# Newton steps and application of the norms on GpSimd, turned rows evacuated by ScalarE, and a new written order

### What does this kernel compute?

```python
def _layernorm(x, axis=-1, eps=1e-05):
    m = jnp.mean(x, axis=axis, keepdims=True)
    v = jnp.var(x, axis=axis, keepdims=True)
    return (x - m) / jnp.sqrt(v + eps)
...
x = x + _L0_xattn_ref(_layernorm(x), ctx, ctx, ...)   # 16 heads of 16
x = x + _L0_ffn_ref(_layernorm(x), ...)               # 8 gated experts, all of them, weighted
x = x + _L1_xattn_ref(_layernorm(x), ctx, ...)        # two attentions of 16 heads of 32, each with an MLP, norms in between
x = x + _L1_ffn_ref(_layernorm(x), ...)               # 64 experts, top 8, at most 128 rows each, and a shared one
x = x + _L2_xattn_ref(_layernorm(x), ctx, ...)        # 16 heads of 16
x = x + _L2_ffn_ref(_layernorm(x), ...)               # 16 linear experts, top 2, and two shared
x = x + _L3_xattn_ref(_layernorm(x), ctx, ctx, ...)   # one head
x = x + _L3_ffn_ref(_layernorm(x), ...)               # gated, 768 wide
```

### Which lines change?

GpSimd becomes a follower of the written order. It takes the three Newton steps and the application of every norm in phases A and C, and the additions of biases and bases that stood beside the norms. VectorE keeps bn_stats, bn_aggr and the first guess. The copies of the turned rows out of PSUM move from VectorE to ScalarE. The scatters (sc0 to sc3) and the fetches (f0 to f3), two indirect DMAs a step, and a memset (one) become steps of the order. Both strings of digits are new. The signals are rearranged, and the loop over the 64 experts keeps its instructions.

```diff
-    "route1": ("lg ra rb rc pos pa pb0 pb1 pb2 pb3 pc given", "gu glu dn res free"),
+    "route1": ("lg ra rb rc pos pa pb0 pb1 pb2 pb3 pc given sc0 sc1 sc2 sc3", "gu glu dn res free"),
...
+            # gpsimd
+            def normalise(L, kind, name, src, dst):
+                st, mv, hv, rstd, nt = L.norm[kind]
+                hv, y, t = hv[0:TQ, 0:1], rstd[0:TQ, 0:1], nt[0:TQ, 0:1]
+                yield f"{name}c"
+                L.var_ready[kind].wait(pool)
+                for i in range(3):
+                    now(pool.tensor_scalar(t, y, y, hv, ALU.mult, ALU.mult))
+                    now(pool.tensor_scalar(y, t, 1.5, y, ALU.subtract, ALU.mult))
+                yield f"{name}d"
+                ...
+                return pool.tensor_scalar(dst, src, mv[0:TQ, 0, 0:1], rstd[0:TQ, 0:1], ALU.subtract, ALU.mult)
+
+            def own_norm(L, b, stage, n, g, beta, base):
+                now((yield from normalise(L, "tail", "n2", xo[b], x1[b])))
+                yield "n2e"
+                now(pool.tensor_tensor(x1[b], x1[b], row(g), ALU.mult))
+                L.xn_ready.by(pool.tensor_tensor(x1[b], x1[b], row(beta), ALU.add))
+                pool.wait_ge(L.xn_ready.sem, tail_count(PHASE_A, stage, n, "n2e", LAST_OF_NORM))
+                L.based.by(pool.tensor_tensor(xo[b], x1[b], row(base), ALU.add))
+                L.xn_ready.by((yield from normalise(L, "tail", "n3", x1[b], L.xn)))
+
+            def block1_tail(L, b, g):
+                L.xn_ready.by((yield from normalise(L, "tail", "n", xo[b], L.xn)))
+                now(pool.tensor_tensor(xo[b], xo[b], x1[b], ALU.add))
+                L.based.by(pool.tensor_tensor(xo[b], xo[b], row(f"g{g}b"), ALU.add))
+
+            def attn2_ahead(L, b, n):
+                ...
+                for i in range(3):
+                    now(pool.tensor_tensor(t, y, y, ALU.mult))
+                    now(pool.tensor_tensor(t, t, hv, ALU.mult))
+                    now(pool.tensor_scalar(t, t, 1.5, None, ALU.subtract))
+                    now(pool.tensor_tensor(y, y, t, ALU.mult))
+                yield "zd"
+                for j in range(KJ):
+                    ins = pool.tensor_scalar(z[:, j, :], z[:, j, :], mv[0:KP, j, 0:1], rstd[0:KP, j:j + 1], ALU.subtract, ALU.mult)
...
+            # scalar
+            def turned(L, b, affine=()):
+                yield "turn"
+                L.xT_sums.wait(act)
+                if not affine:
+                    last = nc.scalar.activation(xnT[b], L.T[:, 0:2 * TQ].rearrange("p (c t) -> p c t", c=2), ACT.Copy)
+                for dst, g, beta in affine:
+                    for c in range(2):
+                        last = nc.scalar.activation(dst[:, c, :], L.T[:, c * TQ:(c + 1) * TQ], ACT.Identity, bias=col(beta, c), scale=col(g, c))
+                L.xnT_ready.by(last)
...
             # vector
-            def normalise(L, kind, src, dst, name):
+            def variance(L, kind, src, name):
...
-                yield from inverse_std(L, kind, TQ, 1, name)
-                yield f"{name}d"
-                return v.tensor_scalar(dst, src, mv[0:TQ, 0, 0:1], rstd[0:TQ, 0:1], ALU.subtract, ALU.mult)
+                yield f"{name}b"
+                guess(L, kind, TQ, 1)
+
+            def guess(L, kind, p, n):
...
                 now(v.tensor_scalar(hv, mv[0:p, 0:n, 1], EPS, 0.5, ALU.add, ALU.mult))
-                now(v.tensor_scalar(y.bitcast(I32), hv.bitcast(I32), -0.5, MAGIC, ALU.mult, ALU.add))
-                for i in range(3):
...
+                L.var_ready[kind].by(v.tensor_scalar(y.bitcast(I32), hv.bitcast(I32), -0.5, MAGIC, ALU.mult, ALU.add))
```

More of the change, by code:

```diff
@@ L133, in before_both @@
         return [(q, stage, m, kind, "v") for m, q in upto(n - 2)]
-    if stage == "attn0" and name == "q" and n == 2:
-        return [(q, "attn1", 1, kind, "av") for q in range(s + 1)]
+    if stage == "attn0" and name == "one" and n == 2:
+        return [(q, stage, n, kind, name) for q in range(s)]
+    if stage == "route1" and name == "sc0" or stage == "xattn" and name == "f0":
+        return [(q, stage, m, kind, name[:-1] + "3") for m, q in upto(n) if (m, q) < (n, s)]
     if name == "za" and n < 2:
@@ L198, in went, with tail_count @@
         state["scores", s] = name in SCORES
+def tail_count(phase, stage, n, name, names):
+    steps = [x[1:3] + x[4:] for x in streams_of(phase)[1] if x[4] in names]
+    return steps.index((stage, n, name)) + 1
+LAST_OF_NORM = ("nd", "n1d", "n2e", "n3d")
 def state_of(phase):
@@ L227 @@
[L227 to L236, removed]
@@ L593, in _, with now @@
             pool.sem_inc(vconst, 1)
-            restart()
-            for L in lanes:
[L597 to L607, removed]
+            def now(ins):
+                pstep.by(ins)
+                pstep.wait(pool)
@@ new lines, in attn0, with attn0_tail @@
+            def attn0(L, b, n):
+                norm = yield from normalise(L, "main", "x", x[b], L.xi)
+                L.xi_ready.by(norm)
+                L.x_based.by(pool.tensor_tensor(x[b], x[b], row("bo0"), ALU.add))
+                yield "one"
+                if n == 2:
+                    L.av_sums.wait(pool, 2 * 4 + 2)
+                    ones_beside_values(L)
+            def attn0_tail(L, b, n):
+                L.xn_ready.by((yield from normalise(L, "tail", "n", x[b], L.xn)))
@@ new lines, in ffn0_tail, with attn1_tail @@
+            def ffn0_tail(L, b, n):
+                L.xn_ready.by((yield from normalise(L, "tail", "n1", x[b], xo[b])))
+                yield from own_norm(L, b, "ffn0", n, "ln1g", "ln1b", "o1b")
+            def block1_tail(L, b, g):
+                L.xn_ready.by((yield from normalise(L, "tail", "n", xo[b], L.xn)))
+                now(pool.tensor_tensor(xo[b], xo[b], x1[b], ALU.add))
+                L.based.by(pool.tensor_tensor(xo[b], xo[b], row(f"g{g}b"), ALU.add))
+            def attn1_tail(L, b, n):
+                yield from block1_tail(L, b, 1)
@@ new lines, in mlp1_tail @@
+            def mlp1_tail(L, b, n):
+                yield from own_norm(L, b, "mlp1", n, "ln2g", "ln2b", "o2b")
+            def attn2_ahead(L, b, n):
+                z = L.ctx[n % 2]
+                st, mv, hv, rstd, nt = L.norm["ahead"]
+                hv, y, t = hv[0:KP], rstd[0:KP], nt[0:KP]
+                yield "zc"
+                L.var_ready["ahead"].wait(pool)
+                for i in range(3):
[6 more added lines that the diff above has]
+                    ins = pool.tensor_scalar(z[:, j, :], z[:, j, :], mv[0:KP, j, 0:1], rstd[0:KP, j:j + 1], ALU.subtract, ALU.mult)
+                L.z_ready.by(ins)
@@ new lines, in attn2_tail, with mlp2_tail @@
+            def attn2_tail(L, b, n):
+                tail = block1_tail(L, b, 2)
+                yield next(tail)
+                yield next(tail)
+                if n == 2:
+                    pool.wait_ge(xn1_stored[L.s], 16 * n)
+                yield from tail
+            def mlp2_tail(L, b, n):
+                norm = normalise(L, "tail", "n", x[b], L.xn)
+                yield next(norm)
+                yield next(norm)
+                if n:
+                    pool.wait_ge(xn1_stored[L.s], 16 * n)
+                L.xn_ready.by((yield from norm))
@@ new lines, in route1 @@
+            def route1(L, b, n):
+                for k in range(TOP1):
+                    if k % 2 == 0:
+                        yield f"sc{k // 2}"
+                    if k == 0:
+                        pool.wait_ge(tok_in, 16)
+                        L.slots_ready.wait(pool)
+                    pool.indirect_dma_start(
+                        token_d, bass.IndirectOffsetOnAxis(ap=scat_all[:, b * TOP1 + k:b * TOP1 + k + 1], axis=0),
+                        tok_all[:, b:b + 1], None, bounds_check=NSLOT - 1, oob_is_err=False).then_inc(scattered, 16)
@@ L608, in _ @@
+            for L in lanes:
+                L.xn_used = False
+            run(PHASE_A, ORDER_A, {
+                ("attn0", "main"): attn0, ("attn0", "tail"): attn0_tail, ("ffn0", "tail"): ffn0_tail, ("attn1", "tail"): attn1_tail,
+                ("mlp1", "tail"): mlp1_tail, ("attn2", "ahead"): attn2_ahead, ("attn2", "tail"): attn2_tail,
+                ("mlp2", "tail"): mlp2_tail, ("route1", "main"): route1})
             release()
@@ L625, in _, with fetch @@
                     gather(r, xidx[r])
-            def fetch(L, b):
-                for k in range(TOP1):
+            def fetch(L, b, ks):
+                for k in ks:
                     at = b * TOP1 + k
@@ L632, in fetch, with xattn, xattn_tail, norm_tail @@
                     ).then_inc(gathered[L.s], 16)
+            def xattn(L, b, n):
+                L.xi_ready.by((yield from normalise(L, "main", "x", x[b], L.xi)))
+                for k in range(0, TOP1, 2):
+                    yield f"f{k // 2}"
+                    if n + 1 < PER_LANE:
+                        if k == 0:
+                            L.y8_free.wait(pool)
```

(159 more changed lines are left out.)

118 lines of the change are left out of this document (56 added, 62 removed).

### What does the profiler show before the change?

The page is one execution under the profiler, slowest core; times in us unless marked ns, Lnnn a source line. Parts: engine busy times, 40 slices in busy tenths (PEclk is TensorE's granted clock), DMA queues, the critical chain, the costliest instruction groups (busy, mean ns, idle before and its releaser), DMA issues.

```text
span 1784.4 us, 34371 instructions
## 1 busy us (share of the span) xinstructions
PE 1489.7 (83%) x13736; PEld 1100.4 (62%) x13736; DVE 1190.7 (67%) x3547; ACT 447.9 (25%) x881; POOL 200.5 (11%) x269
## 2 busy tenths in 40 slices
PE   5789988898779689877888447999677999878999
PEld 3467766687458556656556447888545456654458
DVE  3778887788768686667546732343348787667885
ACT  2321222213332134322344101222223101232111
POOL 0000000000000000002400442333432000110000
PEclk9999998999879899978899778999879999998999
DMA  9000000000000200000000058999511000100000
GB/s 354 6 6 1 1 5 1 2 1 10 6 1 1 108 2 10 2 4 9 2 1 5 8 193 291 280 279 276 171 53 29 14 5 9 34 24 1 1 1 11
DMA packets 44121, 99.03 MB, mean 55 GB/s; under 512 B 8312, under 2 KB 24240, under 8 KB 43088
## 3 DMA queue, kind: packets, MB, share of 16 engines
q1 hardware_dynamic: 35152, 68.01, 11.5%
q0 software_dynamic: 8256, 15.84, 3.5%
q10 hardware_dynamic: 576, 13.25, 1.8%
HBM read 86.78 MB, written 10.29 MB: 54 GB/s over the span
## 4 chain that ended last, share of the span: by engine, by line
PE 53%; DVE 28%; DMA 7%; ACT 6%; issue 4%; SPq 0%; POOL 0%; PEld 0%; DVEq 0%; POOLq 0%; PEldq 0%
PE bank L653 24%; PE bank L698 4%; DVE nmaxw L1349 4%; PE bank L722 4%; ACT M L1125 3%; DMA W<-in_ed 3%; PE bank L669 3%; PE bank L734 3%; DVE M L1363 3%; DMA M<-xn,M 3%; PE bank L749 3%; PE bank L674 2%; DVE x_all L1642 1%; PE bank L718 1%; DVE nt_tail L1315 1%
## 5 line engine op out<-in xcount | busy, mean ns | idle before, releaser
L653 PEld LDWEIGHTS bank<-xnT_all,W 128*128 128x128 f32 (+1 forms) x2624 | 321.4, 197 | 37.4 <-issue 22.1
L653 PE MATMUL bank<-xnT_all,W 128*128 128x112 f32 (+1 forms) x2624 | 331.3, 283 | 9.5 <-DVE slot_all L1589 3.5
L1349 DVE TENSOR_REDUCE nmaxw<-bank 112x4 f32<-112x1500 f32 x96 | 165.2, 1721 | 140.5 <-PE bank L698 139.9
L1125 ACT ACTIVATE M<-bank 125x1344 f32<-125x1344 f32 x96 | 124.0, 1291 | 214.2 <-PE bank L722 213.2
L653 PE MATMUL bank<-W,M 128*112 128x256 f32 (+2 forms) x544 | 146.6, 393 | 14.6 <-DVE x_all L1453 7.2
L653 PE MATMUL bank<-W,xnT_all 128*112 128x512 f32 (+4 forms) x416 | 146.3, 488 | 1.5 <-DVE xnT_all L1326 1.5
L653 PE MATMUL bank<-M,W 128*96 128x128 f32 x1024 | 127.3, 279 | 6.5 <-DMA W<-in_ed 5.3
L653 PEld LDWEIGHTS bank<-M,W 128*96 128x96 f32 x1024 | 118.9, 166 | 19.5 <-DMA W<-in_ed 8.1
L605 POOL DMA_INDIRECT token<-tok_all,scat_all x64 | 60.4, 944 | 593.2 <-DVE slot_all L1589 573.4
L1612 DVE COPY M<-bank 128x256 f32<-128x256 f32 x64 | 27.2, 424 | 143.0 <-PE bank L961 143.0
L698 PE MATMUL bank<-M 32*112 32x375 f32 x768 | 94.5, 565 | 20.7 <-ACT M L1131 9.2
(11 more groups left out here) (228 smaller groups left out, 2221.5 us busy)
## 6 DMA issues: line engine op xcount, KB each, us to landing
W<-in_eg SPq DMA_DIRECT2D x64, 384.0 KB, 4.0
W<-in_ed SPq DMA_DIRECT2D x64, 192.0 KB, 5.0
y<-M SPq DMA_DIRECT2D x64, 128.0 KB, 4.7
W<-in_wc SPq DMA_DIRECT2D x1, 6672.0 KB, 29.6
W<-in_wa ACTq DMA_DIRECT2D x1, 6152.0 KB, 18.4
W<-in_wa ACTq DMA_DIRECT2D x1, 4096.0 KB, 29.8
W<-in_wb SPq DMA_DIRECT2D x1, 3584.0 KB, 11.3
cx<-in_ctxT SPq DMA_DIRECT2D x16, 187.5 KB
```

The lines of the kernel that those rows point to most:

```text
L653: last = nc.tensor.matmul(out, l, r, start=n == 0, stop=n == len(pairs) - 1)
L1125: L.probs_ready.by(nc.scalar.activation(L.PT[0:KP].rearrange("p g j t -> p g (j t)"), L.four[0:KP, :, 0:KJ * TQ], ACT.Exp))
L1349: L.nmax_ready.by(v.tensor_reduce(L.nmaxw[:, c, 16:128:32], L.four[0:TQ, :, 0:TK], AX_X, ALU.max, negate=True))
```

### What were the times without the change?

| what | value |
|---|---|
| median of 3 runs (lowest to highest) | 1790.4 us (1786.1 to 1793.4) |
| the profiled execution, its own time | 1786.2 us |
| its span | 1784.4 us |
| mean granted TensorE clock | 0.928 |
| TensorE matmul busy | 1489.7 us, 83% |
| VectorE busy | 1190.7 us, 67% |
| ScalarE busy | 447.9 us, 25% |
| GpSimd busy | 200.5 us, 11% |
| chain of waits, share of the span | TensorE 53%, VectorE 28%, DMA 7%, ScalarE 6%, issue 4% |

### Faster or slower?

The edit saved 1.7% of the run time.

The kernel after takes 1761.7 us (median of 4 runs, 1758.2 to 1763.5); the kernel before took 1791.9 us beside it (median of 4). The ratio is 0.983, with a 95% interval of 0.980 to 0.986, so the change made it 1.7% faster. The profiled execution took 1758.2 us, its span is 1756.2 us.

What follows compares the result with a forecast made beforehand. It took the fixed order to bound the kernel, with TensorE waiting for VectorE. A quarter of 225 us idle, 56 us, less some 6 us for longer norms gave 1790 - 50 = 1740 us, range 1690 to 1800.

Steps and rivals of the forecast that it cites:

- an order fixed for all engines: In the written order's stretches: neither TensorE nor VectorE alone bounds; TensorE waits for what VectorE gets to late.
- TensorE's idle time as the cap, a quarter of it won: Over four stretches, TensorE's 225.5 us idle caps the gain at the clock of before; a quarter, 56 us, is won.
- 287 us leave VectorE, and it is then far from full: Norm steps, applications, turned-row copies and bases, about 287 of VectorE's 1087 busy us, leave; TensorE alone is then the bound.
- A small GpSimd operation is about as long as VectorE's: In each norm's chain: a small GpSimd operation, 192 ns for a column, is about as long as VectorE's 159 to 218.
- The 6 us given back for longer norms: Where routing ends phase A, with TensorE at 36 of 65 us, longer norms cost some 6 us.
- The strongest way to the other side: Some 110 norms grow 2 us on GpSimd; with DMA waits, 75 us more against 40 won: about 1825; slower 0.17.
- The waits for indirect DMAs in GpSimd's queue, the other part of this way: Waits for indirect DMAs queued in GpSimd reach TensorE, within the 75 us more that includes a third of norm growth.

### Why the prediction held in direction and not in size

**The outcome.** The kernel went from 1791.9 to 1761.7 us, 1.7%, against a forecast of 1740 us from 1790 (2.8%), with 1690 to 1800 as its range. Its main cause is that norms and copies of turned rows left VectorE's queue together with an order written for that: either of the two without the other made the kernel 5% slower. The length that the norms gained on GpSimd took a large part of the win back. With the applications of the norms back on VectorE the kernel took 1791.0 us, with the copies of turned rows back on it 1807.4 us: either one alone uses up the gain of 30 us. (Both runs kept the new order, so the price of an order that no longer fits is in them. The Newton steps, the additions of bases, the DMA steps and the signals were not put back by themselves.) With one of three Newton steps left out on GpSimd, and nothing else changed but the values computed, it took 1701.0 us: of about 102 us taken off GpSimd's work, 93 us of them in 112 norms, 61 us showed.

**What bounds the kernel: an order fixed for all engines.** Right, and more so than the forecast said. The new order with the old engines took 1888.7 us and the new engines in the old order (new steps put in by a simple rule) 1894.1 us, both 5% slower than before, while both together are 1.7% faster. The order and the distribution of work have no separate shares of the gain that could be added.

**TensorE's idle time as the cap, a quarter of it won.** This step failed. TensorE was idle for 294.8 us of the span before and 291.0 us after, 3.7 us less, where 56 us were forecast. Its wait for applied norms rose from 33.4 to 80.3 us and took back nearly all of the 50.6 us that the other waits gave. The other 24.5 us of the 28.2 us by which the span shrank are TensorE's busy time, for the same 13736 matmuls. It fell by 28.5 us in phase A, where the granted clock rose from 0.92 to 0.95, and rose by 5.9 us in phase C, where it fell from 0.93 to 0.90. The forecast had counted the gain at the clock of before, and had no term for this. Over the eight kernels measured, the busy time of phase A's 9016 matmuls is the shorter the higher the clock: 865 us at 0.90, 852 and 862 at 0.92, 840 (twice) at 0.93 and 0.94, 822 and 824 at 0.95, 813 at 0.96. In phase C of the kernel after the matmul of 128 x 128 by 128 x 112 took 421 ns in the median where the clock was 0.62 (1259 to 1273 us) and 275 ns where it was 1.00 (1410 to 1460 us). So the missing term was 24.5 of the 28.2 us. That the clock did all of the 24.5 us, and what raised it, was not shown.

**287 us leave VectorE, and it is then far from full.** The amount was right: the groups that left sum to 286.8 us, and the sum of all its groups fell by 278.5 us, as those that stayed took 8.3 us more. (Its busy time, which counts overlapping records once, fell by 266 us.) That this makes TensorE alone the bound was wrong. VectorE's 28% of the chain of waits became 16%, and GpSimd came in with 15%: 500 us of chain became 544 us on the two.

**A small GpSimd operation is about as long as VectorE's.** This is the mis-sized term. The price was taken from a one-column copy of 192 ns. The two operations of a Newton step measured 361 and 305 ns against 218 and 159 on VectorE, and the application of 112 x 256, which the forecast gave no length at all, 1254 ns against 414. From its first Newton operation to its end a norm takes 3.76 us on GpSimd and took 1.75 us on VectorE. The 6 us given back for longer norms were far too few: one Newton step alone is worth 61 us. The Trainium skill, "GPSIMD Engine Reference", section 4.1 "Engine selection", puts two-input operations at about 2x slower than VectorE and one-input ones at roughly line rate; the trace agrees on the first (the addition of a base took 732 ns against 424, 1.7x). It does not on the second for a tensor_scalar with two per-partition operands, which has one tensor input and is 3.0x slower here; the measurement decides.

**The strongest way to the other side** was 0.5 us for each of the six steps, 2 us more per norm and 1825 us in the end. The length came as named, 2.0 us more per norm, but by another sum: from start to start each of the six took 0.42 us where VectorE took 0.22, 1.14 us in all, and the application added 0.84 us. The time didn't come, and why the longer norms still left a gain isn't settled in full. The runs do show that stops don't weigh the same everywhere: the kernel after has ScalarE standing for 212 us in front of copies of turned rows (115.4 + 52.2 + 44.3), and with those copies back on VectorE, which then stood for 114.5 us in front of them, the kernel took 46 us more. The waits for indirect DMAs in GpSimd's queue, the other part of this way, were measured only with the rest of phase C's change, which cost 9 us.

**Phases not told apart.** The forecast made one sum for the whole kernel. Phase A gave 38.8 us and phase C lost 15.3 us. With phase C as before and the rest as after the kernel took 1752.4 us, 9 us less than the whole change (14 us less, measured against the kernel before beside each), phase C being 513.1 us in place of 522.0; the kernel's runs spread over 12 us. Before the change TensorE was idle for 65.2 us of phase C, with VectorE busy for 71% of it.

### What carries over to other kernels?

In a kernel whose engines follow one written order, price moved work twice: by what it frees, and by what each moved operation adds to the chain through it, in the form it will have on the new engine. A copy of one column did not measure a tensor_scalar with two operands per partition. In these runs an operation that waits long for others cost less on an engine with little else in its queue. An assignment and its order are to be changed, and judged, together.

### What did the runs show of the hardware?

- A GpSimd tensor_scalar with two per-partition operands took 1254 ns on 112 x 256 and 361 ns on one column, and one with a constant and a per-partition operand 305 ns on one column; a GpSimd addition of two tiles of 112 x 256 took 732 ns. The plain tile addition is the shorter one by far.
- VectorE and GpSimd operations that ran at the same time on SBUF were stretched. In the kernel after, VectorE's mask multiplication of 112 x 1792, two inputs in SBUF and 2026 ns in the median, began 0.6 us before an application on GpSimd; it took 2.49 us, and the application 3.02 us:

```profile
202.69 2.49 DVE L1615 TENSOR_TENSOR M<-M,consts 112x1792 f32<-112x1792 f32 x1 [0.26 <-ACT M L1315]
...
203.28 3.02 POOL L627 TENSOR_SCALAR xo_all<-x_all,mv_tail,rstd_tail 112x256 f32<-112x256 f32 x1
```

  The application ended 1.12 us behind the end of VectorE's operation. Three of the 672 one-column Newton operations took 2.2 us in place of 0.3; each ran beside a mask multiplication and ended 0.05 to 0.2 us behind it:

```profile
236.30 2.19 POOL L620 TENSOR_SCALAR nt_tail<-rstd_tail,hv_tail 112x1 f32<-112x1 f32 x1
236.42 2.02 DVE L1615 TENSOR_TENSOR M<-M,consts 112x1792 f32<-112x1792 f32 x1
```

  Over the whole kernel it is small: the VectorE operations that are in both kernels sum to 8 us more in the kernel after. The Trainium skill, "SBUF — State Buffer", section "Who interferes with whom", says that a VectorE instruction with two SBUF inputs contends with a GpSimd one that reads SBUF; the trace agrees.
- ScalarE took 444 ns for a turned half of 128 x 112 with gain and offset where VectorE took 388, and 356 ns for a plain copy of 128 x 224 where VectorE took 388.
